# Side jobs of a Mamba block in their own order for the last chunk and the end, PSUM banks for the end, and a skip product issued later

**Trace summary.** One profiled execution on the slowest core, in us unless ns is written; L12 is line 12 of the kernel. 1 busy time (PEld: TensorE's weight loads), 2 busy tenths in 40 slices (PEclk: granted clock), 3 DMA queues, 4 the chain that ended last, 5 costly groups with the idle time before them and its releaser, 6 DMA issues.

```text
span 2071.2 us, 27781 instructions
## 1 busy us (share of the span) xinstructions
PE 1750.8 (85%) x7776; PEld 957.2 (46%) x7776; DVE 1829.5 (88%) x2230; ACT 1427.0 (69%) x2755; POOL 1805.5 (87%) x796
## 2 busy tenths in 40 slices
PE   3355679898988989888898989889898989898998
PEld 1112245444545545444554545454454545444475
DVE  2799999999999999989999999999999999999810
ACT  3566777777677777767777776777677677866522
POOL 1999999998989899998999989898999989899601
PEclk8686889999999999999999999999999999998999
DMA  5645464445536544553654455365544535554000
GB/s 174 146 108 121 116 148 119 108 115 125 130 84 151 119 119 114 123 134 72 150 119 113 111 131 133 74 150 119 130 112 114 142 81 123 118 146 112 13 8 13
DMA packets 146768, 235.04 MB, mean 113 GB/s; under 512 B 22064, under 2 KB 46896, under 8 KB 146096
## 3 DMA queue, kind: packets, MB, share of 16 engines
q1 hardware_dynamic: 146608, 233.18, 46.4%
HBM read 190.11 MB, written 42.99 MB: 113 GB/s over the span
## 4 chain that ended last, share of the span: by engine, by line
PE 51%; DVE 15%; POOL 13%; issue 11%; DMA 4%; ACT 3%; SPq 1%; DVEq 0%; POOLq 0%; ACTq 0%
PE bank L644 12%; PE bank L593 8%; POOL hs L1066 7%; PE y_ps L659 6%; PE bank L639 6%; PE bank L626 5%; DVE decay L986 5%; PE bank L607 5%; DVE hs L976 4%; POOL hs L1078 4%; DVE hs L986 3%; PE bank L597 2%; DMA dx_rep<-rep_scratch 2%; PE bank L587 2%; POOL z_dt L1023 2%
## 5 line engine op out<-in xcount | busy, mean ns | idle before, releaser
L1066 POOL TENSOR_TENSOR hs<-dx_rep,b_rep 128x2048 f32<-128x2048 f32 x256 | 1162.6, 4542 | 113.0 <-PE y_ps L659 100.0
L986 DVE TENSOR_TENSOR_SCAN decay<-decay,state,hs 128x512 f32<-128x512 f32 x640 | 796.5, 1276 | 47.5 <-ACT decay L798 42.1
L798 ACT ACTIVATE decay<-dt_rep,a_sb 128x512 f32<-128x512 f32 x1024 | 690.4, 685 | 26.8 <-DMA dt_rep<-rep_scratch 8.5
L986 DVE TENSOR_TENSOR_SCAN hs<-decay,state,hs 128x512 f32<-128x512 f32 x384 | 487.4, 1269 | 12.1 <-ACT decay L798 11.2
L1078 POOL TENSOR_TENSOR hs<-hs,c_rep 128x1024 f32<-128x1024 f32 x192 | 454.0, 2364 | 0.8 <-ACT state L812 0.7
L976 DVE TENSOR_TENSOR hs<-decay,c_rep 128x1024 f32<-128x1024 f32 x320 | 384.7, 1202 | 0.0
L659 PE MATMUL y_ps<-hs,nsum 128*32 128x512 f32 x2048 | 293.3, 652 | 87.3 <-POOL hs L1078 87.3
L644 PE MATMUL bank<-w_o_sb,r_t 128*128 128x256 f32 x1024 | 287.5, 443 | 64.9 <-DVE silu L883 63.3
L644 PEld LDWEIGHTS bank<-w_o_sb,r_t 128*128 128x128 f32 x1024 | 226.0, 225 | 119.8 <-DVE silu L883 72.7
L593 PE MATMUL bank<-xn_t,w_in_sb 128*128 128x512 f32 x512 | 247.1, 622 | 13.0 <-DVE silu L883 6.5
L639 PE MATMUL bank<-ident,r 128*128 128x128 f32 x1920 | 245.0, 281 | 10.7 <-ACT low_t L763 10.3
(11 more groups left out here) (101 smaller groups left out, 1763.6 us busy)
## 6 DMA issues: line engine op xcount, KB each, us to landing
dx_rep<-rep_scratch SPq DMA_DIRECT2D x256, 256.0 KB, 4.7
dt_rep<-rep_scratch SPq DMA_DIRECT2D x256, 256.0 KB, 7.6
b_rep<-bc_scratch SPq DMA_DIRECT2D x256, 64.0 KB, 2.1
rep_scratch<-z_dt SPq DMA_DIRECT2D x64, 256.0 KB, 2.5
rep_scratch<-e_dt SPq DMA_DIRECT2D x64, 256.0 KB, 2.7
c_rep<-bc_scratch SPq DMA_DIRECT2D x256, 64.0 KB, 2.1
xin<-in_u SPq DMA_DIRECT2D x16, 512.0 KB, 4.4
xr<-in_u SPq DMA_DIRECT2D x16, 512.0 KB, 4.0
```

The lines of the kernel that those rows point to most:

```text
L798: nc.scalar.activation(decay[:, j, :], dt_rep[m % 2][:, j, :], ACT.Exp, scale=a_sb[:, J * s + j:J * s + j + 1]).then_inc(decay_ready, 1)
L986: v.tensor_tensor_scan(hs[s % 4][:, j, :] if kept else decay[:, j, :], decay[:, j, :], hs[s % 4][:, j, :], state[:, b, n:n + 1], ALU.mult, ...
L1066: nc.gpsimd.tensor_tensor(hs[s % 4][:], dx_rep[m % 2][:], b_rep[:, k, :].unsqueeze(1).to_broadcast([P, J, T]), ALU.mult).then_inc(input_re ...
```

**Starting point.**

- median of three runs: 2069.94 us (2068.56 to 2070.49)
- the profiled execution: 2073.05 us, span 2071.2 us
- mean granted clock of TensorE: 0.922
- PE busy: 1750.8 us, 85%
- VectorE (DVE) busy: 1829.5 us, 88%
- GpSimd (POOL) busy: 1805.5 us, 87%
- ScalarE (ACT) busy: 1427.0 us, 69%

**Computes.**

```python
# u: (4, 2048, 256) f32; the whole computation is f32
x = u
x = x + ssm(layernorm(x))          # selective state space layer
x = x + moe(layernorm(x))          # top-2 of 4 experts, one shared FFN with LoRA

def ssm(u):                        # D_INNER 512, D_STATE 16, DT_RANK 16
    x, z = split(u @ W_in.T + b_in, 2)
    delta_raw, B, C = split(x @ W_x.T + b_x)
    delta = softplus(delta_raw @ W_dt.T + b_dt)
    A = -exp(A_log)
    for t:                         # a scan over 2048 positions
        h = h * exp(delta[t][:, None] * A) + x[t][:, None] * (delta[t][:, None] * B[t][None])
        y[t] = (h * C[t][None]).sum(-1)
    return ((y + x * D) * z * sigmoid(z)) @ W_out.T + b_out

def moe(x):                        # F = 1024, E = 4, rank 4
    w = top2(softmax(x @ Wg.T + bg))
    base = x @ Wi.T
    h[e] = relu(base + (x @ A[e].T) @ B[e].T)
    return sum(w[e] * (h[e] @ Wo.T) for e in top 2)
```

**Patch.** Four things are done. The steady tables have new orders. The body of the last chunk (LAST) and the end (END) have tables of their own, and the end is one body instead of two. In the end `decay` and `y_ps` serve as five more banks, once the scans are done with them, and the last chunk's jobs F and J are split: Y and Z are the parts of F and J that need neither the last block of the gate nor the routing. The skip product goes into `y_ps` behind the second sum of a block instead of ahead of the first. Besides, R of the last chunk, and its A2 and O2, go from GpSimd to VectorE.

```diff
--- before.py
+++ after.py
@@
 PE_SIDE = [
-    "T0 late | J2 late, T1 late, S2 late",
-    " | J3 late",
-    " | A0 pre, A1 pre, K0 late",
-    "S3 late | T2 late",
-    "F0 post, E0 main, F1 post, F2 post, F3 post | J4 late, B0 pre, B1 pre, B2 pre",
-    " | T3 late, B3 pre",
-    "E1 main | J5 late",
-    "S4 late | C0 pre",
-    "D0 pre, K1 late, S5 late | T4 late",
-    "D1 pre, G0 post | G1 post, T5 late",
-    "E2 main, J6 late, H0 post | S6 late",
-    "K2 late | ",
-    " | J7 late, E3 main",
-    " | I0 post, S7 late, T6 late",
-    "J0 post | D2 pre, T7 late, S0 post, J1 post",
-    " | D3 pre, K3 late, S1 post",
+    "S1 late, J2 late | S2 late",
+    " | J3 late, T1 late",
+    "S3 late, A0 pre | K0 late",
+    "F0 post, T2 late | A1 pre, F1 post, F2 post, E0 main, F3 post",
+    " | B0 pre, T3 late, B1 pre",
+    "J4 late | B2 pre",
+    "B3 pre, S4 late, E1 main | ",
+    "J5 late, C0 pre | ",
+    "S5 late | D0 pre, K1 late",
+    "T4 late, E2 main, D1 pre | T5 late",
+    "G0 post, G1 post | H0 post",
+    "J6 late, J7 late, S6 late | K2 late",
+    "S7 late, T6 late | E3 main",
+    "T7 late, I0 post | J0 post, K3 late",
+    " | D2 pre, S0 post",
+    "J1 post | D3 pre, T0 post",
 ]
...
+PE_LAST = [
+    " | S1 late",
+    "J2 late | S2 late, T1 late",
+    "F0 post, J3 late | S3 late, E0 main",
+    "K0 late | T2 late, F1 post, F2 post",
+    " | F3 post",
+    "J4 late, T3 late | S4 late, E1 main",
+    "K1 late, T4 late | J5 late",
+    " | S5 late",
+    "E2 main, T5 late | ",
+    "G0 post | G1 post",
+    "J6 late, H0 post, S6 late | K2 late",
+    "J7 late | S7 late, T6 late",
+    "T7 late | K3 late, I0 post",
+    "E3 main, J0 post | S0 post, J1 post, T0 post",
+    "S1 post | T1 post, J2 post",
+    "K0 post | S2 post",
+]
...
+PE_END = [
+    "J3 late, J4 late, T2 late | ",
+    "J5 late, Y0 post, S3 late | T3 late, F0 post, S4 late, Y1 post",
+    "Y2 post, S5 late, Y3 post, F1 post | F2 post, F3 post, T4 late",
+    "K1 late, J6 late, T5 late, G0 post | S6 late",
+    "G1 post | J7 late",
+    "H0 post | K2 late, Z0 post, S7 late, I0 post, T6 late",
+    "T7 late | J0 post",
+    "Z1 post, S0 post | K3 late, Z2 post, J1 post, T0 post, J2 post",
+    "Z3 post, J3 post | S1 post, S2 post, Z4 post, T1 post",
+    "T2 post, J4 post | S3 post",
+    "Z5 post | J5 post, S4 post, K0 post, T3 post",
+    " | Z6 post, S5 post, Z7 post",
+    "K1 post | T4 post",
+    " | J6 post, T5 post, J7 post, S6 post",
+    " | K2 post, S7 post, T6 post",
+    " | T7 post, K3 post",
+]
...
+DVE_END = [
+    " |  |  | ",
+    "Y3 post, F0 post |  |  | F1 post",
+    "F2 post | F3 post, P0 post | P1 post | A2 post",
+    "O2 post, H0 post |  | H1 post | ",
+    "H2 post | H3 post | H4 post, K1 late | H5 post",
+    "H6 post | H7 post |  | ",
+    " | H8 post, K2 late |  | ",
+    " | M0 post | M1 post | H9 post, K3 late",
+    " | R0 post |  | R1 post, R2 post",
+    " |  |  | ",
+    " | R3 post |  | K0 post",
+    " | R4 post |  | ",
+    " | R5 post |  | ",
+    " |  | K1 post | ",
+    " | R6 post, K2 post | R7 post | ",
+    " |  |  | K3 post",
+]
...
+POOL_END = [
+    "",
+    "",
+    "",
+    "",
+    "",
+    "",
+    "",
+    "W0 post",
+    "",
+    "",
+    "",
+    "",
+    "",
+    "",
+    "",
+    "",
+]
...
+def tables(c):
+
+    if isinstance(c, int) and c >= NC - 1:
+        return LAST if c == NC - 1 else END
+    return SIDE
...
+    fills, count = {}, [0] * (BANKS + J + 1)
+    for c in range(-1, NC + 1):
+        if c >= NC - 1:
+            free = [x - UNITS for x in free]
+        if c == NC:
+            free += [1, 1, 2, 2, 6]
+        for name, when, at in bank_jobs(c):
+            if when not in parts_of(c):
+                continue
+            q = c + AHEAD[when]
+            if c < NC - 1:
+                b = bank[name]
+            elif c == NC and name in ("F1", "F3"):
+                b = fills[f"F{int(name[1]) - 1}", q][0]
+                free[b] = max(freed_at(c, name, when), 0) + 1
+            else:
+                b = free.index(min(free))
+                free[b] = max(freed_at(c, name, when) or 0, at) + 1
+            count[b] += 1
+            fills[name, q] = (b, count[b])
+    return bank, fills
...
+        banks += [decay[:, j, :] for j in range(J)] + [y_ps]
+        filled = [sem(f"filled{i}") for i in range(len(banks))]
+        freed = [sem(f"freed{i}") for i in range(len(banks))]
...
-            for c in range(LOOP_TO, NC + 2):
+            for c in range(LOOP_TO, NC + 1):
...
+            def wait_scans(b):
+
+                if b < BANKS + J:
+                    h = (b - BANKS) // 2
+                    pe.wait_ge(prod_vector, vector_products(NC - 1, STEPS - 1, h))
+                    pe.wait_ge(state_kept, 2 * STEPS * NC - 1 + h)
+                else:
+                    pe.wait_ge(gated_ready, M * NC)
...
-                b = BANK[job[:2]]
-                ps = banks[b]
-
-                at_least(pe, freed[b], used(job[:2], c, AHEAD[when]) - 1)
+                early = {"Y": "F", "Z": "J"}.get(letter)
+                b, count = used(early + str(i) if early else job[:2], c, AHEAD[when])
+                ps, cols = banks[b], slice(0, D)
+                if is_last(q) and letter in "YF":
+                    cols = slice(i % 2 * D, i % 2 * D + D)
+                if not (is_last(q) and letter in "FJ"):
+                    at_least(pe, freed[b], count - (2 if letter == "Y" and i % 2 else 1))
+                    if b >= BANKS and count == 1:
+                        wait_scans(b)
...
-                elif letter == "F":
-                    pe.wait_ge(gated_ready, M * (q + 1))
-                    for k in range(M):
-                        pe.matmul(ps[:, 0:D], gated[odd][:, k, i * P:(i + 1) * P], w_out_sb[:, k, :], start=k == 0, stop=False)
-                    mm = pe.matmul(ps[:, 0:D], ones[:], b_out_st[:], start=False, stop=True)
+                elif letter in "YF":
+
+                    ks = range(M) if not is_last(q) else range(M - 1) if letter == "Y" else range(M - 1, M)
+                    pe.wait_ge(gated_ready, M * q + ks[-1] + 1)
+                    for k in ks:
+                        pe.matmul(ps[:, cols], gated[odd][:, k, i * P:(i + 1) * P], w_out_sb[:, k, :], start=k == 0 and not (is_last(q) and i % 2), stop=False,
+                                  skip_group_check=is_last(q))
+                    if letter == "Y":
+                        return
+                    mm = pe.matmul(ps[:, cols], ones[:], b_out_st[:], start=False, stop=True, skip_group_check=is_last(q))
                 elif letter == "H":
...
-                elif letter == "J":
+                elif letter in "ZJ":
+
                     t, half = divmod(i, 2)
                     cols = slice(half * 512, (half + 1) * 512)
-                    if i == 0:
+                    if letter == "J" and i == 0:
                         needs("I", 0)
-                    for k in range(KD):
-                        pe.matmul(ps[:], x2_t[odd][:, k, t * P:(t + 1) * P], w_i_sb[:, k, cols], start=k == 0, stop=False)
-                    mm = pe.matmul(ps[:], low_t[0:64, t * P:(t + 1) * P], lora_st[0:64, cols], start=False, stop=True)
+                    if letter == "Z" and i == 0:
+                        needs("G", 0, 1)
+                    if letter == "Z" or not is_last(q):
+                        for k in range(KD):
+                            pe.matmul(ps[:], x2_t[odd][:, k, t * P:(t + 1) * P], w_i_sb[:, k, cols], start=k == 0, stop=False,
+                                      skip_group_check=is_last(q))
+                    if letter == "Z":
+                        return
+                    mm = pe.matmul(ps[:], low_t[0:64, t * P:(t + 1) * P], lora_st[0:64, cols], start=False, stop=True,
+                                   skip_group_check=is_last(q))
...
                 if k == 0:
                     at_least(pe, gated_ready, M * c + m)
-                    pe.matmul(y_ps[:], skip[:, m, :], x_t[odd][:, m, :], start=True, stop=False, skip_group_check=True)
                 if s in POOL_STEPS:
                     pe.wait_ge(prod_vector, vector_products(c, s, 0))
                     pe.wait_ge(prod_pool, pool_products(c, s))
                 else:
                     pe.wait_ge(prod_vector, vector_products(c, s, 1))
                 for j in range(J):
-                    mm = pe.matmul(y_ps[32 * j:32 * j + 32, :], nsum[:], hs[s % 4][:, j, :], start=False,
+                    mm = pe.matmul(y_ps[32 * j:32 * j + 32, :], nsum[:], hs[s % 4][:, j, :], start=k == 0,
                                    stop=k == KG - 1, skip_group_check=True)
                 mm.then_inc(nsum_done, 1)
+                if k == 1:
+                    pe.matmul(y_ps[:], skip[:, m, :], x_t[odd][:, m, :], start=False, stop=False, skip_group_check=True)
 
             def body(c, par, parts):
...
+                elif letter == "R":
+
```

(261 more changed lines are left out.)

27 lines of the change are left out of this document (5 added, 22 removed), and 102 rows, old and new, of tables (ACT_END, ACT_LAST, ACT_SIDE, DVE_END).

**Outcome.** The edit saved 3.8% of the run time.

The changed kernel takes 1992.06 us (median of four runs, 1982.89 to 1996.33) against 2069.74 us before: a ratio of 0.9619, with a 95% interval of 0.9583 to 0.9655. It is 78 us faster, three times the 25 us that were forecast, and outside the forecast range of 2028 to 2060 us.

What follows compares the result with a forecast made beforehand. The prediction took TensorE to bound the end and VectorE the steady bodies. From 2070 us it took 16 us for the end and 9 us for the steady bodies, giving 2045 us, with a range of 2028 to 2060 us.

Steps and rivals of the forecast that it cites:

- TensorE sets the end: After the scans, near 1950 us: TensorE sets the time, busy 40.00 then 38.52 of 40 us, so work leaving it shortens the kernel.
- The work that left the end: End: one K, two T and one J with its S move to the last body's table, together 10.3 us.
- The 7 us for R on VectorE, the early parts of F and J and shorter hand-overs: End: TensorE was said to wait through 5.82 us of "issue" ahead of GpSimd's last sum; removing this and shorter hand-overs gives 7 us.
- The last body, counted at no change: Last chunk's body: no jobs ahead for a next chunk and paced by VectorE, so nothing was counted.
- 16 were forecast: End: 17 us gained, less 1 us for holes in the chain from the router to the last K.
- The steady bodies: Steady bodies: VectorE is the bound, most of GpSimd's wait is slack; 0.7 us a body, some 9 us in all.
- The forecast's way to a slower kernel: Steady bodies: new orders make VectorE wait 2 us more in each of 13, +26 us, giving 2080 us; slower had chance 0.04.
- The skip product: Steady bodies: a later skip product shortens the way to the first sum; counted within the 0.7 us a body.

Runs made afterwards that it cites:

- the two-row edit: The kernel before with only D0, K1, S5 (row 8) and K2 (row 11) of the steady TensorE table issued behind the sum of states: 2024.02 us, ratio 0.9779.

**Why the prediction had the right sign and a third of the size.**

- **That TensorE sets the end was right.** From the last scan to the end TensorE was busy for 103.2 of 113.1 us before, and for 83.5 of 88.3 us after.
- **The work that left the end was mis-sized.** The forecast was one K, two T and one J with its S, 10.3 us. Counted by matmuls after the last scan, one K went (128 to 112), about two T (126 to 96) and three J (56 to 44), and TensorE's busy time fell by 19.7 us. T cost 3.9 us less, the first part of J 5.5 us less and K 8.0 us less. A K takes 3.65 us, so 4.4 us of the 8.0 came from faster Ks: two took 5.34 and 6.04 us before, and the granted clock of the stretch rose from 0.95 to 1.00. No term of the forecast stood for that.
- **The 7 us for R on VectorE, the early parts of F and J and shorter hand-overs were worked out from a misreading.** A piece of 5.82 us called "issue" in the chain of waits was taken for TensorE waiting. TensorE ran the second half of a K, a J, an S and a T in it, and then waited 1.62 us for GpSimd's sum. What the 7 us stood for measured 5.1 us: TensorE's idle time in the end fell from 9.9 to 4.8 us. With R, A2 and O2 put back on GpSimd it was 6.1 us, and the end took 89.2 us against 88.3. Without the early parts of F and J it was 10.3 us, and the end took 92.5 us. So the early parts carry most of it, and not the engine of R. The last body, counted at no change, took 3.1 us more. The end and the last body together gave 21.7 us, where 16 were forecast; that the two lie so near is partly luck, as too little work was counted and too much waiting.
- **The steady bodies are the step that failed.** The forecast took VectorE as the only bound, held most of GpSimd's 7.2 us of waiting in a body to be slack, and counted 0.7 us a body, 9 us in all. The body fell by 4.2 us, from 120.2 to 116.0, and the 15 bodies gave 53.4 us. GpSimd has 112 us of work in a body, both before and after, and VectorE 114 and 113. GpSimd is nearly as tight as VectorE, so its waits were not slack: with its waits for the sums cut from 7.2 to 3.7 us by one small edit, the body fell by 3.6 us. The forecast's way to a slower kernel, 2 us more waiting of VectorE in a body, did not come: VectorE's idle time in the ten bodies from 500 to 1700 us fell from 63.7 to 33.9 us.
- **The main cause of the measured gain** is the place of three TensorE jobs relative to the sum of states: D0, a short projection that gives delta, and K1 and K2, parts of the last product with 16 matmuls each. Before, D0 and K1 in row 8 of the steady table and K2 in row 11 were issued ahead of the row's sum. TensorE takes its matmuls in order, and it stood there for VectorE's `dt_st` (21.7 us in ten bodies) and `silu` (41.5 us). The sum that frees GpSimd's buffer came late: in the body that was read, GpSimd stood still for 4.56 us behind row 8 and for 1.47 us behind row 11. With only these jobs (and S5, one matmul of 0.49 us between them) moved behind the sum, and nothing else of the change, the old kernel took 2024.0 us: 46 of the 78 us. With only D0, K1 and K2 moved back ahead of the sum, the changed kernel took 2039.4 to 2047.5 us: about 51 of the 78 us were lost again. The Trainium skill, "TensorE: Matmul & The Clock Gate", section "The mechanism", has matmuls as "strict FIFO, no reordering"; the trace agrees, with D0 at 1187.99 us, K1 at 1188.77 and the sum at 1194.53 in the order of the table.
- **The skip product was given the right sign for the wrong reason.** It was counted as a shorter way to the first sum. In the new orders it is worth 14 us by the medians (put back early, 2006.2 us against 1992.1), and 22 to 23 us between executions with like granted clocks (2005.1 and 2006.0 us at 0.945, 1982.9 us at 0.946). In the old orders the same move cost 30 us (2100.6 us). There the product stands ahead of a block's third sum, and a new wait of GpSimd for such a sum came up, 2.4 us a body; no run shows that this wait is what cost the 30 us. The skip product isn't the main cause, and its worth hangs on what stands around it.
- **The warning that was there.** Over the whole span the chain of waits of before had 51% PE and 15% DVE, and in the ten bodies from 500 to 1700 us alone 57% PE and 11% DVE. The forecast took VectorE as the steady bound from its work and its few waits. A chain that stands for half its time on an engine that isn't the busiest is a reason to look at that engine's order; in the changed kernel TensorE has 15% of the chain in the same stretch.
- What stays open: the rest of the gain in the 15 bodies, 8.3 us between the two-row edit and the full change, wasn't divided among the other moves, and it is smaller than what two traces of the same steady code can differ by (1731.6 and 1714.0 us in the 15 bodies, see the last section). The link from the later skip product to the waits for `decay` in the old orders was not shown.

**What to carry to other kernels.**

Where one engine carries both a pacing sum and side jobs, issue the sum first and put behind it any job that may stand for a late input or a held bank. Here three jobs in two table rows (with one short matmul between them) were worth 46 us of 2070. Don't write off a wait as slack because its engine isn't the busiest: compare its work in a period with the period (112 of 120 us here, 114 for the busiest engine), and look at the chain of waits in a steady stretch. Before counting a piece called "issue" as a hole, look at what each other engine did in it.

**What the runs showed of the hardware that was not expected.**

- K (16 matmuls of 128x256) took 3.65 to 3.72 us as a rule, but 5.41 us right behind a 2.15 us wait in a steady body and 6.04 us as the last of the kernel before. The granted clock was 0.81 from 1186 to 1195 us and 0.67 from 2060 to 2071 us, each a mix of the levels 1.2 and 2.4 GHz. In the ten bodies from 500 to 1700 us K1 took 5.41 us in nine. With the wait cut to 0.23 us the same K took 3.72 us in nine of ten. The Trainium skill, "TensorE: Matmul & The Clock Gate", section "What's actually happening", puts it as "the default state is throttled, and activity releases the throttle"; the trace agrees, with K1 at 5.41 us behind the idle time and 3.72 us without it. So a TensorE wait can be paid twice.
- It isn't always paid twice. With the skip product moved in the old orders K1 took 3.72 us in all ten bodies, behind the same 2.2 us wait.
- This is also where the spread of the changed kernel comes from. In each of the ten steady bodies of its trace TensorE waits twice for ScalarE shortly ahead of K0, the first K of a body: 1.6 to 1.8 us (once 0.9) and 1.0 to 1.1 us. K0 then takes 4.95 to 5.33 us at a granted clock of 0.69 to 0.75. F, which stands behind it, comes late, VectorE waits for it, in nine of the ten for 1.52 us, and a body takes about 116 us. With R, A2 and O2 put back on GpSimd, which leaves the steady code as it is, K0 takes 3.72 us at 1.00 in seven of the ten bodies, in six of them behind the same two waits. VectorE doesn't wait for F in those seven, and three of them take 113.6 us. The whole executions go with the granted clock too: the changed kernel took 1982.89 us at 0.946, 1989.51 at 0.941 and 1994.61 and 1996.33 at 0.936, a spread of 13 us, where those of before lie within 2. What decides whether a body gets the lower clock behind the same waits stays open.
